# One 1 KB transfer from the front of the weight stream, issued first on ScalarE's queue

## The edit

A scratch tile of 16 by 16 float32 words is added in the on-chip memory. ScalarE's queue gets a transfer into it before the one of the constants: 16 pieces of 64 bytes, taken 8 KB apart from the first 128 KB of `stream`, which belong to the first weight block. Nothing reads the tile. SyncE waits for the transfer's semaphore as its very last step. The tile stands in the middle of the list of tiles, and the new semaphore in the middle of the list of semaphores.

```diff
@@ -22,6 +22,7 @@
 WS = 64.0
 HID, FFN, BIT, SERIES = 512, 1248, 1376, 6
 GATE, UP, DOWN = 0, 1, 2
+PROBE_STEP = 2048
 
@@ -201,6 +202,7 @@
         euler = sb("euler", [P, G], F32)
         zeros = sb("zeros", [P, 256], F32)
+        probe = sb("stream_probe", [16, 16], F32)
         xabs = sb("x_abs_sum", [P, TT], F32)
@@ -241,6 +243,7 @@
         stored = sem("stored")
+        probed = sem("probed")
         const_ready = sem("const_ready")
@@ -414,6 +417,7 @@
             sp.wait_ge(stored, 16 * len(OUT_PARTS))
+            sp.wait_ge(probed, 16)
 
@@ -544,6 +548,7 @@
+            nc.scalar.dma_start(probe[:, :], stream[0:16 * PROBE_STEP].rearrange("(p c) -> p c", p=16)[:, 0:16]).then_inc(probed, 16)
             nc.scalar.dma_start(cst[:, :], consts).then_inc(got_consts, 16)
             act.wait_ge(const_ready, 1)
```

## The program it belongs to

```python
def _L0_attn_ref(hidden_states, ...):
    approx_up = hidden_states @ up_w.T
    gate_pre = hidden_states @ gate_w.T
    delta = gate_pre - local_point
    ...
    approx_out = approx_up @ local_approx_output.T
    for idx in range(G):
        m = idx + 1
        dterm = jnp.exp(log_delta * m - discount_factor[idx])
        ...
        approx_out = approx_out + tmp @ fuse_weight[:, :, idx].T
    ffn_out = jax.nn.silu(hidden_states @ ffn_gate_w.T) * (hidden_states @ ffn_up_w.T) @ ffn_down_w.T
    return approx_out + ffn_out

def _L0_ffn_ref(x, w_gate, w_up, w_down, s_gate, s_up, s_down):
    xq = int4_quant(x)
    gate = bitlinear(xq, w_gate, s_gate)
    up = bitlinear(xq, w_up, s_up)
    gate = jnp.square(jax.nn.relu(gate))
    inter = int8_quant(up * gate)
    return bitlinear(inter, w_down, s_down)

x = L0_attn_hidden_states
xn = _layernorm(x, axis=-1)
x = x + _L0_attn_ref(xn, ...) + _L0_ffn_ref(xn, ...)
```

## The kernel as it stood

| | |
|---|---|
| time, median of 2 runs | 89.25 us (88.6 to 89.9) |
| time of the profiled execution | 90.04 us |
| span of the profiled execution, core 6 (slowest) | 87.9 us |
| spans of the 8 cores | 84.8 to 87.9 us |
| granted TensorE clock | 1.0 on seven cores, 0.98 on core 5 |
| busy: TensorE, VectorE, ScalarE | 74.8, 72.0, 63.8 us |
| bytes moved by DMA | 20.41 MB, mean 232 GB/s |
| chain that ended last | VectorE 50%, DMA 28%, ScalarE 6%, TensorE 5% |

### One profiled run, no edit

How to read it: one execution, slowest core, us unless ns; L and a number is a source line. 1 busy time by engine, 2 the same in 40 slices (tenths; PEclk the granted TensorE clock), 3 DMA queues, 4 the chain that set the end, 5 groups by cost and what they waited for, 6 DMA issues and landing times.

```text
span 87.9 us, 1393 instructions; the slowest of 8 cores (84.8 to 87.9 us)
## 1 busy us (share of the span) xinstructions
PE 74.8 (85%) x483; PEld 46.5 (53%) x486; DVE 72.0 (82%) x166; ACT 63.8 (73%) x101; POOL 4.1 (5%) x8
## 2 busy tenths in 40 slices
PE   4985999499678999993999578999999999967980
PEld 1324778187466877852867274445444544413450
DVE  1168990689999997399999999999999998998280
ACT  4246933999779956999699979998999994940000
POOL 0000000060000000200000700000000002000000
PEclk9999999999999999999999999999999999999999
DMA  0979979978999999999999999818997004344033
GB/s 6 216 191 319 234 229 351 371 186 231 299 279 271 374 315 334 343 340 313 324 345 336 352 381 373 245 22 182 357 310 276 7 0 89 75 90 82 0 119 119
DMA packets 8790, 20.41 MB, mean 232 GB/s; under 512 B 3600, under 2 KB 3984, under 8 KB 8784
## 3 DMA queue, kind: packets, MB, share of 16 engines
q1 hardware_dynamic: 8640, 20.25, 75.0%
q10 hardware_dynamic: 144, 0.07, 0.3%
HBM read 19.08 MB, written 0.52 MB: 223 GB/s over the span
## 4 chain that ended last, share of the span: by engine, by line
DVE 50%; DMA 28%; ACT 6%; PE 5%; SPq 4%; issue 3%; ACTq 0%
DMA w_bit_raw_gate_down<-in_stream 15%; DMA up_rings<-in_stream 13%; DVE w_down_split L643 9%; DVE w_bit L664 6%; PE bank L910 5%; DVE up_rings L633 5%; DVE w_bit L670 4%; DVE up_rings L724 4%; DVE h_split L717 3%; DVE prod_max_of_chunk L731 3%; DVE h L710 3%; DVE w_bit_down L670 2%; DVE w_bit_down L664 2%; ACT w_bit L494 2%; ACT L455 1%
## 5 line engine op out<-in xcount | busy, mean ns | idle before, releaser
L845 PE MATMUL bank<-xT_split,up_rings 128*128 128x256 f16 (+1 forms) x264 | 31.5, 273 | 6.0 <-DVE up_rings L633 4.6
L845 PEld LDWEIGHTS bank<-xT_split,up_rings 128*128 128x128 f16 (+1 forms) x264 | 25.1, 100 | 12.5 <-DVE up_rings L633 6.6
L633 DVE SCALAR_TENSOR_TENSOR up_rings<-up_rings 128x1024 f16<-128x1024 f32 (+2 forms) x12 | 13.2, 1107 | 3.1 <-ACT up_rings L480 3.1
L869 PE MATMUL bank<-w_down_split,h_split 128*128 128x512 f16 (+1 forms) x60 | 13.8, 379 | 0.8 <-DVE w_down_split L643 0.8
L480 ACT ACTIVATE up_rings<-up_rings 128x1024 f16<-128x1024 f32 (+1 forms) x10 | 10.2, 1033 | 0.7 <-DMA up_rings<-in_stream 0.6
L643 DVE SCALAR_TENSOR_TENSOR w_down_split<-w_down_raw,w_down_split 128x1024 f16<-128x1024 f32 (+2 forms) x10 | 10.5, 1055 | 0.2 <-ACT w_down_split L486 0.2
L486 ACT ACTIVATE w_down_split<-w_down_raw 128x1024 f16<-128x1024 f32 (+2 forms) x10 | 9.2, 919 | 2.0 <-DMA w_down_raw<-in_stream 2.0
L869 PE MATMUL bank<-w_down_split,term_split 128*128 128x512 f16 x42 | 10.1, 379 | 0.3 <-DVE w_down_split L643 0.3
L869 PEld LDWEIGHTS bank<-w_down_split,h_split 128*128 128x128 f16 (+1 forms) x60 | 5.8, 98 | 7.9 <-DVE w_down_split L643 1.3
L888 PE MATMUL bank<-w_bit,xqT 128*128 128x512 bf16 (+1 forms) x46 | 9.7, 356 | 0.1
L888 PEld LDWEIGHTS bank<-w_bit,xqT 128*128 128x128 bf16 x48 | 4.6, 98 | 5.0 <-DVE h L710 0.4
(11 more groups left out here) (83 smaller groups left out, 89.8 us busy)
## 6 DMA issues: line engine op xcount, KB each, us to landing
up_rings<-in_stream SPq DMA_DIRECT2D x9, 512.0 KB, 9.3
w_down_raw<-in_stream SPq DMA_DIRECT2D x7, 512.0 KB, 15.7
w_bit_raw_gate_down<-in_stream SPq DMA_DIRECT2D x4, 688.0 KB, 9.7
w_bit_raw_up<-in_stream SPq DMA_DIRECT2D x4, 688.0 KB, 15.1
w_bit_raw_gate_down<-in_stream SPq DMA_DIRECT2D x2, 768.0 KB, 8.3
w_bit_raw_gate_down<-in_stream SPq DMA_DIRECT2D x2, 512.0 KB, 8.6
xin<-in_x SPq DMA_DIRECT2D x2, 256.0 KB, 4.1
up_rings<-in_stream SPq DMA_DIRECT2D x2, 256.0 KB, 6.4
```

The costliest lines, as they stand in the source:

```text
L633: nc.vector.scalar_tensor_tensor(split_pair(p, 1)[:, cols], raw_pair(p)[:, cols], WS, split_pair(p, 0)[:, cols], ALU.mult, ALU.subtract).t ...
L845: ins = nc.tensor.matmul(to, up_weights(p, wp, side, k), xT[:, xp, k, :], start=(k == 0 and wp == xp), stop=(k == KC - 1 and xp == 1))
L869: ins = nc.tensor.matmul(acc[t][:, :], a, down_weights(u, wp), start=(u == 0 and ap == wp), stop=(u == ND - 1 and ap == 1))
```

## Measured

Run time went up by 1.8%.

The changed kernel is slower: 91.25 us in the median of 11 runs (90.41 to 92.78) against 89.7 us in the median of 10 runs of the kernel before. The ratio is 1.0178, 95% interval 1.0109 to 1.0247, or 1.6 us. Every ratio in this document compares only the faster executions of both kernels, because some executions of either kernel are a few per cent longer, while medians and ranges are over all executions. The profiled execution took 92.53 us, which makes it one of the longer ones, with a span of 90.4 us on core 2, the slowest.

The account below looks back on a forecast made before the run. The prediction took the weight stream's arrival to bound the first 15 us. The later constants were swallowed by slack, traffic cost 0.004 us and nothing was removed: 0.0 us on the path from 89.25 us, so 89.2 us, range 88.2 to 90.3 us.

Parts of the forecast that it names:

- The price of the issue: On ScalarE's queue, the added DMA issue ahead of the constants takes 0.39 us, the same as the constants' issue.
- The step that failed: On ScalarE's queue, the constants land about 0.4 us later, at 4.57 instead of 4.17 us.
- The slack: ScalarE's square root waits for VectorE until 5.14 us; identity cast ends at 4.88 us, delay swallowed with 0.26 us spare.
- The stream bounds the first 15 us: In the first 15 us, arrival of the weight stream binds, not ScalarE's queue; one transfer spans 3.55 to 15.15 us.
- The traffic and the last wait: On the DMA engines, 1 KB adds 0.004 us; the last wait is met some 80 us before it is asked.
- The strongest other way: Touching the stream early spares its first large transfers a start-up cost; 87.5 us if half of 3.5 us reaches the end.

## Afterwards

### Why the prediction was wrong

The forecast was 89.2 us, no change, in a range up to 90.3 us; the kernel took 91.25 us, 1.0178 times the time before. The main cause is that the constants, issued 0.43 us later (1.16 instead of 0.73 us), landed up to 3.8 us later on half of the cores and held back the first matmuls there, by 1.3 to 2.7 us; the second half of `x`, beside which they now landed, came later too and is a part of it. With the late issue alone, at 1.19 us and without the added transfer, the ratio was 1.0147 (1.0036 to 1.0257); with the added transfer doubled and put behind the constants it was 0.9921 (0.9799 to 1.0043). The two intervals just touch, and with the single transfer put behind the constants the ratio was 0.9994 (0.9856 to 1.0131). The times rule out that the transfer costs 1.8% when it stands behind the constants; that the late issue does is carried by the traces, which had the late landings whenever the constants were issued at 1.16 us or later and in none of the other kernels.

- **The price of the issue held.** The prediction priced the added issue at 0.39 us; it took 0.40 us, and the constants' issue began 0.43 us later.
- **The step that failed: a later issue taken for an equally later landing.** The prediction let the constants land 0.4 us later, at 4.57 us, inside 0.66 us of slack. The cast of the identity, their first reader on ScalarE, began at 4.66 to 5.05 us on four cores and at 6.77 to 7.52 us on the other four. Before, the constants left together with the first half of `x` (both at 0.73 us) and landed with it; after, they left together with its second half and landed 0.1 to 0.2 us behind that. The landing moved by a whole neighbour on the other queue, not by an issue. An issue at 0.90 us, still ahead of the second half, cost nothing that can be measured (1.0013, interval 0.9936 to 1.009). The Trainium skill has a rule that bears on this, in "DMA: Bandwidth & Descriptors", section "Queues, rings and completion order": the queues of SyncE and ScalarE are rings on the same 16 engines, and a transfer's semaphore increment "lands only after every earlier write from that SDMA engine, across its queues". By that rule the constants' increment trails those writes of the second half of `x` that came before it, as in the changed kernel, where the cast began at 6.77 us behind a landing at 6.6 us on core 0 and at 4.66 us behind 4.5 us on core 5. With the late issue alone, at 1.19 us, the constants landed 0.2 to 0.4 us ahead of that half. No run here tells this rule from a plain sharing of the engines.
- **The slack was real, but far too small.** The prediction read 0.66 us of slack ahead of the square root on core 6, and there were 0.62 to 1.06 us on all eight cores. It could swallow 0.4 us, but the cast came 3.0 to 3.8 us later on the four late cores, and the cast stands ahead of the square root in ScalarE's order.
- **"The stream bounds the first 15 us" did not hold as a bound.** The chain of core 6 began with a weight transfer, but on cores 2 and 5 of the kernel before it began with `x` and ran over the first matmuls, so nothing there could hide a late start. On the four late cores of the changed kernel, the first matmul on the diagonal began at 8.83 to 9.59 us, and SyncE issued the next weight blocks at 13.31 to 14.98 us instead of 11.02 to 12.05 us, because the ring's buffers came free later; on the other four it issued them at 11.20 to 11.63 us. On core 2 the first pass over the quantized weights began at 27.36 instead of 23.98 us. A late start of the matmuls is handed on to the stream. With the constants issued at about 4 us, the first matmul came 7.3 us later on the latest core (14.89 instead of 7.57 us) and the kernel took 9.4% longer, about 8.6 us; for 5 us of that time the DMA engines moved nothing. A lower granted clock (0.90 against 0.94 in the mean) goes with those 9.4% and is not separated from them.
- **A second cost on the latest cores: the clock.** On core 2, TensorE had been idle for 3.03 us when the first matmuls on the diagonal came, and on core 4 for 2.17 us. The granted clock of core 2 fell from full speed (2.4 GHz) to half of it (1.2 GHz) in the slices from 9 to 16 us. The 16 matmuls took 3.75 us there and 3.60 us on core 4, against twice 1.13 us before. "TensorE: Matmul & The Clock Gate" in the Trainium skill describes these two levels, in its Part 1. No such fall was seen on cores 0 and 7, which were late too after idle times of 2.34 and 2.78 us. With the late issue alone (ratio 1.0147) no core's clock fell in the first 16 us of the profiled execution. So the clock adds to the cost on single cores, but a slower kernel does not need it.
- **The traffic and the last wait were free, as forecast.** Two such transfers behind the constants cost nothing that can be measured (0.9921, interval 0.9799 to 1.0043), with the added tile, semaphore and last wait in place.
- **The strongest other way was sought on the wrong side.** The prediction gave it to a stream whose start is spared a cost, and read low rates from 2 to 13 us on core 6. That core was the exception: from 2.2 to 13.2 us it moved 238 GB/s, the other seven 268 to 281 GB/s. In the changed kernel the eight cores moved 258 to 277 GB/s in that time, so no gain shows, and the kernel with two such transfers behind the constants did not get measurably faster.

What stays open is how the loss divides between the constants' own landing and the later landing of the second half of `x`. With the cast moved back on ScalarE the constants no longer held anything on the way to the first matmul; VectorE waited for the second half of `x` until 6.85 to 7.89 us on four cores. The changed kernel then took 1.0075 (1.0003 to 1.0146) and the kernel before with the same move 1.0036 (0.9942 to 1.0131), too close to tell.

### What to carry to other kernels

In this kernel the small transfer that the first operations wait for had to be issued together with the first bulk transfer, ahead of the second, although another queue carried the bulk. To price an added issue ahead of it, ask beside which transfers of the other queues it will now leave, and give it their landing on every core, not the length of the issue. A chain that begins with a weight stream does not prove that a late start is free: if the stream's buffers are emptied by the late engines, the delay comes back with the next blocks.

### What the runs showed of the hardware that was not expected

- The landing of a 72 KB transfer jumps with its place among the others. It landed 2.6 to 3.8 us after an issue at 0.73 us, 2.9 to 3.8 us after one at 0.90 us, 3.3 to 6.9 us after one at 1.16 or 1.19 us, and 8.2 to 9.2 us after one at 3.6 to 4.1 us. The 1 KB transfer, issued at 0.73 us, took 2.3 to 3.0 us.
- ScalarE's DMA issue did not wait for a table load and an activation that precede it in the program: it left at 0.90 us while the 1.28 us load from 0.72 us still ran.
- The same transfer pair lands very unevenly over the cores. The second half of `x` took 3.3 to 6.1 us in one execution of the changed kernel, and which cores are late changes from run to run. With the constants out of its way (issued at 3.6 to 4.1 us) it landed at 4.4 to 4.9 us on all eight cores; in the five kernels with the constants issued at 0.72 to 0.90 us it landed at 4.5 to 7.2 us, in the three with 1.16 or 1.19 us at 4.5 to 7.9 us.
